# The gates of the first layer's feed-forward net: from VectorE's product out of PSUM to a scaled read by ScalarE and a product by GpSimd

**Trace summary.** The page is one execution under the profiler, slowest core; times in us unless marked ns, Lnnn a source line. Parts: engine busy times, 40 slices in busy tenths (PEclk is TensorE's granted clock), DMA queues, the critical chain, the costliest instruction groups (busy, mean ns, idle before and its releaser), DMA issues. The chain is left out here.

```text
span 4169.3 us, 52633 instructions
## 1 busy us (share of the span) xinstructions
PE 3619.8 (87%) x12456; PEld 1279.6 (31%) x12456; DVE 3346.0 (80%) x5035; ACT 2370.6 (57%) x3622; POOL 2397.8 (58%) x1611
## 2 busy tenths in 40 slices
PE   6888888888888888888874889999999969999998
PEld 2222222222222222222221233333333324444444
DVE  6999999999999999999951888878888856566655
ACT  4767667676667766677641366666666633333332
POOL 3888888888888888888851122212222224444444
PEclk8898998989889899898987799989999879999999
DMA  4111211112111021110111111111111122322231
GB/s 148 62 57 36 71 62 61 57 35 71 62 66 57 31 71 62 66 61 31 66 51 57 60 45 62 40 54 53 40 62 54 40 72 86 121 96 87 88 122 57
DMA packets 146903, 268.68 MB, mean 64 GB/s; under 512 B 16574, under 2 KB 40014, under 8 KB 146286
## 3 DMA queue, kind: packets, MB, share of 16 engines
q1 hardware_dynamic: 146670, 266.62, 19.3%
HBM read 226.23 MB, written 38.34 MB: 63 GB/s over the span
## 5 line engine op out<-in xcount | busy, mean ns | idle before, releaser
L1067 POOL TENSOR_TENSOR state<-state,c_rep 128x1024 f32<-128x1024 f32 x512 | 1202.0, 2362 | 304.3 <-DVE state L915 289.6
L915 DVE TENSOR_TENSOR_SCAN state<-decay,p_drive 128x1024 f32<-128x1024 f32 x512 | 1170.7, 2286 | 60.0 <-DVE p_drive L907 17.7
L1751 DVE TENSOR_REDUCE row_max<-p_scores 128x1 f32<-128x512 f32 x1088 | 685.4, 680 | 158.7 <-PE p_scores L1497 156.7
L1645 ACT ACTIVATE probs_T<-p_scores_T 128x512 f32<-128x512 f32 x1024 | 563.8, 597 | 341.7 <-PE p_scores_T L1515 336.8
L726 ACT ACTIVATE decay<-dt_rep,a_neg 128x511 f32<-128x511 f32 x1030 | 672.1, 711 | 80.5 <-DVE state L915 78.7
L907 DVE TENSOR_TENSOR p_drive<-dtu_rep,p_b 128x1024 f32<-128x1024 f32 x512 | 627.3, 1225 | 61.5 <-issue 17.3
L472 PE MATMUL p_y<-state,w 128*32 128x512 f32 x2064 | 611.9, 675 | 44.3 <-DVE u L886 44.2
L2498 POOL TENSOR_TENSOR gated<-gated,route_rep 128x512 f32<-128x512 f32 x256 | 325.2, 1276 | 304.0 <-ACT gated L2240 297.6
L1497 PE MATMUL p_scores<-k_stack,q_stack 72*128 72x512 bf16 x1088 | 453.0, 429 | 32.3 <-DMA q_stack<-q_k_scratch 19.4
L1515 PE MATMUL p_scores_T<-q_stack,k_stack 75*128 75x512 bf16 x1024 | 412.9, 413 | 56.2 <-DMA q_stack<-minus_max_parts 44.3
L745 ACT ACTIVATE ffn_raw<-p_ffn,w 128x512 f32<-128x512 f32 x208 | 142.5, 685 | 528.8 <-PE p_ffn L532 257.4
(11 more groups left out here) (230 smaller groups left out, 4583.9 us busy)
## 6 DMA issues: line engine op xcount, KB each, us to landing
route_rep<-route_scratch SPq DMA_DIRECT2D x256, 256.0 KB, 4.7
c_rep<-c_scratch SPq DMA_DIRECT2D x136, 256.0 KB, 3.0
dt_rep<-dt_scratch SPq DMA_DIRECT2D x130, 256.0 KB, 3.1
dtu_rep<-dt_scratch SPq DMA_DIRECT2D x130, 256.0 KB, 3.0
k_stack<-q_k_scratch SPq DMA_DIRECT2D x216, 96.0 KB
q_stack<-q_k_scratch SPq DMA_DIRECT2D x216, 96.0 KB
dt_scratch<-dt_dtu SPq DMA_DIRECT2D x34, 512.0 KB, 3.9
q_k_scratch<-q_k_parts SPq DMA_DIRECT2D x36, 384.0 KB, 2.8
```

The source lines that it names most:

```text
L915: nc.vector.tensor_tensor_scan(flat(pair(hs, j)), flat(pair(dA, j)), flat(p_dr[:, :, :]), 0.0, ALU.mult, ALU.add).then_inc(scanned.sem, 1)
L1067: nc.gpsimd.tensor_tensor(pair(hs, j), pair(hs, j), crep[:, j % NG0, :].unsqueeze(1).broadcast_to([P, 2, T]), ALU.mult)\
L1645: nc.scalar.activation(pt[:, i % RP, :], p_st[i % 2][:, :], ACT.Exp).then_inc(exped.sem, 1)
L1751: nc.vector.tensor_reduce(mx[:, j, h:h + 1], p_s[i % 3][:, :], AX.X, ALU.max).then_inc(maxed.sem, 1)
```

**Starting point.**

| what | value |
|---|---|
| median of 3 runs | 4172.75 us (4157.46 to 4176.79) |
| the profiled execution | 4171.08 us |
| its span | 4169.3 us |
| mean granted TensorE clock | 0.904 of full speed |
| PE, DVE busy over the span | 3619.8 us (87%), 3346.0 us (80%) |
| ACT, POOL busy over the span | 2370.6 us (57%), 2397.8 us (58%) |

**Task.**

```python
def _selective_scan(u, dt, A, Bm, Cm, D):
    def step(h, inp):
        ut, dtt, Bt, Ct = inp
        dA = jnp.exp(dtt[..., None] * A)
        h = dA * h + dtt[..., None] * Bt[:, None, :] * ut[..., None]
        y = jnp.einsum('bdn,bn->bd', h, Ct)
        return (h, y)
...
def _L0_ffn_ref(x, ...):
    h = jax.nn.silu(_tlin(x, w1_w, w1_s)) * _tlin(x, w2_w, w2_s)
    h = jax.nn.gelu(_tlin(h, h1_w, h1_s), approximate=False)
    h = jax.nn.gelu(_tlin(h, h2_w, h2_s), approximate=False)
    return _tlin(h, w3_w, w3_s)
```

**Modification.** The product of the silu half with the second product was one VectorE instruction for each block, which read `p_f`, scaled it and multiplied it by `ffn_raw` (half-steps 41, 44, 47, 50). Now ScalarE reads `p_f` with the scale into `ffn_gated` (37, 39, 41, 43), and GpSimd multiplies that by `ffn_raw` in SBUF (43, 45, 47, 49). TensorE's second product moves from 39, 42, 45, 48 to 36, 38, 40, 42. The first inner product begins at 54 where it began at 51; its last block stands whole at 63, and that block's read and the first Gelu move into the start of the next sequence. The second inner product, the third product and what follows start one or two half-steps later.

```diff
-    f_gated = signal("vector", "f_gated", FK, FK)
+    f2_read = signal("scalar", "f2_read", FK, FK)
+    f_gated = signal("gpsimd", "f_gated", FK, FK)
     g1_ready = signal("tensor", "g1_ready", FK, FK)
-    g1_read = signal("scalar", "g1_read", FK, FK)
-    g1_gelu = signal("scalar", "g1_gelu", 1, 1)
+    g1_read = signal("scalar", "g1_read", FK, FK + 1)
+    g1_gelu = signal("scalar", "g1_gelu", 1, 2)
...
@@ -510,12 +511,13 @@
             if m == 0:
                 pe.wait_ge(f1_read.sem, f1_read.at(s))
             else:
-                pe.wait_ge(f_gated.sem, f_gated.at(s, m))
+                pe.wait_ge(f2_read.sem, f2_read.at(s, m))
             nc.tensor.matmul(p_f[:, :], W("w2")[:, m * P:(m + 1) * P], fxT[:, :],
                              start=True, stop=True).then_inc(f2_ready.sem, 1)
 
         def f_hidden1(s, m, k):
             if k == 0 and m == 0:
+                pe.wait_ge(f2_read.sem, f2_read.at(s))
                 pe.wait_ge(f_gated.sem, f_gated.at(s))
             elif k == 0:
                 pe.wait_ge(g1_read.sem, g1_read.at(s, m))
...
-            if at in (39, 42, 45, 48):
-                f_second(s, (at - 39) // 3)
-            if at in (51, 52, 54, 55, 57, 58, 60, 61):
-                m, k = divmod(at - 51, 3)
+            if at in (36, 38, 40, 42):
+                f_second(s, (at - 36) // 2)
+            if at in (54, 55, 57, 58, 60, 61):
+                m, k = divmod(at - 54, 3)
                 f_hidden1(s, m, 2 * k)
                 f_hidden1(s, m, 2 * k + 1)
+            if at == 63:
+                for k in range(FK):
+                    f_hidden1(s, FK - 1, k)
 
         def feed_end(s, at):
-            if at in (4, 5, 7, 8, 10, 11, 13, 14):
-                m, k = divmod(at - 4, 3)
+            if at in (6, 7, 9, 10, 12, 13, 15, 16):
+                m, k = divmod(at - 6, 3)
                 f_hidden2(s, m, 2 * k)
                 f_hidden2(s, m, 2 * k + 1)
-            if at in (18, 19):
-                f_third(s, at - 18)
+            if at in (20, 21):
+                f_third(s, at - 20)
...
+        nc.tensor.matmul(p_f[:, :], ident, hs[:, RH - 1, :], start=True, stop=True)
...
+        def f_second_read(s, m):
+            act.wait_ge(f2_ready.sem, f2_ready.at(s, m + 1))
+            if m == 0:
+                act.wait_ge(f3_ready.sem, f3_ready.at(s - 1))
+            nc.scalar.activation(fg[:, m, :], p_f[:, :], ACT.Copy,
+                                 scale=W("w2_s")[:, m:m + 1]).then_inc(f2_read.sem, 1)
+
...
-            if at in (53, 56, 59, 62):
-                f_read(g1_ready, g1_read, "h1_s", f_gated, s, s, (at - 53) // 3)
-            if at == 62:
+            if at in (37, 39, 41, 43):
+                f_second_read(s, (at - 37) // 2)
+            if at in (56, 59, 62):
+                f_read(g1_ready, g1_read, "h1_s", f_gated, s, s, (at - 56) // 3)
+
+        def feed_end(s, at):
+            if at == 1:
+                f_read(g1_ready, g1_read, "h1_s", f_gated, s, s, FK - 1)
                 f_activate(s, g1_read, g1_gelu, fg, ACT.Gelu)
-
-        def feed_end(s, at):
-            if at in (6, 9, 12, 15):
-                f_read(g2_ready, g2_read, "h2_s", g1_gelu, s, s, (at - 6) // 3)
-            if at == 15:
+            if at in (8, 11, 14, 17):
+                f_read(g2_ready, g2_read, "h2_s", g1_gelu, s, s, (at - 8) // 3)
+            if at == 17:
                 f_activate(s, g2_read, g2_gelu, fg, ACT.Gelu)
-            if at == 22:
+            if at == 23:
                 f_out(s)
...
+        act.wait_ge(setup_pe, 1)
...
-        def f_gate(s, m):
-
-            dve.wait_ge(f2_ready.sem, f2_ready.at(s, m + 1))
-            if m == 0:
-                dve.wait_ge(f_silu.sem, f_silu.at(s))
-                dve.wait_ge(f3_ready.sem, f3_ready.at(s - 1))
-            nc.vector.scalar_tensor_tensor(out=fg[:, m, :], in0=p_f[:, :],
-                                           scalar=W("w2_s")[:, m:m + 1], in1=fr[:, m, :],
-                                           op0=ALU.mult, op1=ALU.mult).then_inc(f_gated.sem, 1)
-
...
-            if at in (41, 44, 47, 50):
-                f_gate(s, (at - 41) // 3)
...
-            if at == 24:
+            if at == 25:
...
+        def f_gate(s, m):
+            pool.wait_ge(f2_read.sem, f2_read.at(s, m + 1))
+            if m == 0:
+                pool.wait_ge(f_silu.sem, f_silu.at(s))
+            nc.gpsimd.tensor_tensor(fg[:, m, :], fg[:, m, :], fr[:, m, :], ALU.mult).then_inc(f_gated.sem, 1)
...
+            if at in (43, 45, 47, 49):
+                f_gate(s, (at - 43) // 2)
...
-            if at == 25:
+            if at == 26:
```

**Forecast.** The prediction took VectorE to set the pace in the first layer: 4172.75 us, less 28 for the gates, plus 38 for stalls and 1 for the tail, about 4184 us, range 4143 to 4222.

**After the run.** The edit cost 1.2% of the run time.

| | before | after |
|---|---|---|
| median | 4171.99 us (4 runs, 4157.46 to 4176.79) | 4220.81 us (4 runs, 4214.11 to 4234.73) |
| profiled execution / its span | 4171.08 / 4169.3 us | 4234.73 / 4232.9 us |
| mean granted TensorE clock | 0.904 | 0.896 |
| DVE, POOL busy over the span | 3346.0, 2397.8 us | 3306.9, 2477.1 us |
| first scan to end of the last scan | 2072.1 us | 2123.6 us |

The change makes the kernel slower: the ratio is 1.0122, 95% interval 1.0101 to 1.0143, some 49 us. The two traces differ by more than that because the one of after is of the slowest of its four runs. From the first scan to the last the trace shows 51.5 us more, and from there to the start of the net's last product 112.3 us against 106.2.

What follows compares the result with a forecast made beforehand.

Steps and rivals of the forecast that it cites:

- VectorE saves 1.8 us per sequence: First layer: four gates leave VectorE, each costing 0.44 us there; 1.8 us saved per sequence, 28 us over 16 passes.
- GpSimd's fourth gate comes late: Among GpSimd's state products: last gate ready about 955.0, so TensorE's first inner product waits and B's broadcast ends near 961.2.
- That stall: VectorE waits for the broadcast of B for pair 30: 2.4 us per sequence, 38 us in all.
- a second stall near the sequence boundary: Rival: packed inner products stall VectorE again at the sequence boundary, near 4215 us; slower by over 0.5% had chance 0.33.
- Stalls and savings add up: Whole kernel: saving, stall and tail were summed, 4172.75 - 28 + 38 + 1, about 4184 us.
- Without the stall the kernel takes 4145 us: Rival: GpSimd or TensorE some 3 us less late, stalls vanish, about 4145 us; faster by over 0.5% had chance 0.27.
- The tighter packing of the inner products: TensorE's inner products stand closer together; this may add some tenths, with no term in the sum.
- The serial tail: The kernel's serial tail grows by about 1 us through the last product.

**Why the prediction was wrong.**

- **The measured outcome and its cause.** The kernel went from 4172 to 4221 us, ratio 1.0122 (1.0101 to 1.0143); 4184 was predicted, as a change of less than 0.5%, with a range of 4143 to 4222, so the measured time lies at its very edge. The main cause is that the four gates now stand late in GpSimd's list, at half-steps 43 to 49, in a stretch of 57 us in which GpSimd has no pause of over 0.4 us, and that TensorE, then ScalarE, and through them the next sequence's own work wait behind the last one. Each sequence takes 133.18 us in place of 129.81. With nothing but the gates put at 43 to 46, the ratio to the kernel before fell to 1.0016 (1.0000 to 1.0033) and the sequence to 129.84 us: nearly all of the loss is back, with all of the change's instructions still there.
- **VectorE saves 1.8 us per sequence, and the time falls by it.** The size is right, a little low: 2.03 us. The first gate stood next to another instruction that already filled the gap, so it alone gave 0.66 us, and the others 0.45 to 0.47. But no kernel with the gates off VectorE came out faster than the kernel before.
- **GpSimd's fourth gate comes late, and the first inner block waits for it and runs at the lower clock.** Right in mechanism and nearly in size. TensorE waited 2.93 us for the gate, ran its first 3.8 us at 0.50 of full clock, and VectorE waited 1.80 us at the multiply for which 2.4 was forecast.
- **That stall is the only large one.** This is the step that failed: the sum has no term for any other stall. VectorE waits 1.14 us more behind the second product (TensorE stands 5.18 us for ScalarE's read, as ScalarE is behind too) and 3.1 us more for the mixer's output projection (Gelu and the normalisation of the next sequence come behind the late inner product, and TensorE stands 4.38 us for them). The prediction named a second stall near the sequence boundary as a rival, 4215 us, and left it out of the sum. That this rival comes close to the measured time is in part luck: it put the stall down to the closer packing of the inner products, and with only these (and the parts of the net behind them) moved, VectorE lost 0.32 us per sequence there.
- **Stalls and savings add up.** Wrong as a way of counting. Three kernels that each took away or shortened one of VectorE's waits (the projection kept whole, the second product later, the first inner block spread over two pairs) measured 4229, 4236 and 4238 us and the same 133.2 us per sequence: each wait came back at another pair. The sequence was no longer timed by VectorE's work plus its stalls. The traces point to a cycle through the other three engines, and the saved 2.03 us lay on an engine that no longer bound.
- **Without the stall the kernel takes 4145 us.** Wrong too. With the gates at 43 to 46 the stall behind the first inner block is gone (3.71 us to the next scan), and the kernel took 4184 us beside 4180 for the kernel before: VectorE then waits 0.95 us more at the output projection and 1.16 us more behind the second product than in the kernel before. That this equals the time predicted for the change itself is chance.
- **The tighter packing of the inner products adds some tenths.** Too low: with the gates left on VectorE and only the inner products and what follows them moved back, the kernel took 4199 us beside 4176, ratio 1.0053 (1.0035 to 1.0070). The sequence alone took 1.06 us more than before, 0.67 of it at pair 23, where VectorE waits for the second product, and 0.32 at the output projection. How much of this is still in the kernel with the gates at 43 to 46, made up for by VectorE's lighter work, was not separated.
- **The serial tail grows by 1 us.** Mis-sized: from the end of the last scan to the start of the net's last product it went from 106.2 to 112.3 us. Of these 6.1 us 4.9 are there already when the last product of the silu half starts (46.8 us against 41.9), ahead of every instruction of the net that was changed for that sequence; why was not followed up.

What stays open: the links of the cycle between the output projection and the next softplus are read from idle times, not tried one by one, and what holds the sequence near 129.85 us when the gates are early, or nearly empty, is not known.

**What to carry to other kernels.**

When work moves to an engine with slack on average, look at where in its list it is put: behind a stretch without pauses the last of it comes late, and every in-order engine that waits for it hands that on. If several fixes each remove a stall and the time of one repetition stays exactly the same, stop removing stalls; look for the cycle that closes over the repetition, and shorten a link of that. Here one line that moved three instructions by one to three half-steps gave back 1%. Shorter work in such a link need not shorten the chain: with the gates cut to 0.2 us TensorE began its block 1.3 us earlier and lost 0.9 of it again at the lower clock.

**What was not expected of the hardware.**

An instruction on VectorE can cost less than its time. In the kernel before a gate of 731 ns between a scan and the multiply that waits for that scan lengthened the pair from 3.71 to 4.15 us: it started 0.09 us before the scan's recorded end, and the multiply 0.09 us before the gate's, while without a gate the multiply starts 0.1 us after the scan's end. The four gates, 2.9 us of busy time, gave 2.03 us when they left.

A wait of 2.93 us on TensorE costs more than itself: the eight passes behind it took 5.76 us, where they take 3.70 at full clock (granted 1.00 in the kernel before). The Trainium skill ("TensorE: Matmul & The Clock Gate", "Part 1: The HAM clock gate") has two clock levels, 1.2 GHz after idling and 2.4 GHz once busy; the trace agrees, with 0.50 granted right behind the wait and 1.00 later in the same block of the kernel with the gates at half-steps 43 to 46.

Spans on GpSimd can be a little off. State products run back to back start every 2.34 us (16.39 us for seven) and are recorded with 2.36 each. The Trainium skill ("Perfetto Trace Analysis", "GPSIMD Engine Instruction") advises timing them by the distance between starts; the difference here is 1%, and of no weight.
